# Feed-forward part: transposes of the next group's tiles behind blocks 0, 2, 4, 6, statistics behind blocks 1, 3, 5, 7

**Trace summary.** How to read it: one execution, slowest core, us unless ns; L and a number is a source line. 1 busy time by engine, 2 the same in 40 slices (tenths; PEclk the granted TensorE clock), 3 DMA queues, 4 the chain that set the end, 5 groups by cost and what they waited for, 6 DMA issues and landing times. The chain is left out here.

```text
span 2916.5 us, 69132 instructions
## 1 busy us (share of the span) xinstructions
PE 2607.1 (89%) x23879; PEld 2247.8 (77%) x23879; DVE 1523.9 (52%) x3435; ACT 1342.8 (46%) x3112; POOL 913.9 (31%) x1973
## 2 busy tenths in 40 slices
PE   8699899998699999986888888888888878999998
PEld 5577777777498888875777777777777757999997
DVE  5477777777556666663333333333333344555555
ACT  1577777777533333324444444444444434333332
POOL 2355555555333343330111111111111122232322
PEclk9799999999799999996756565666666669999999
DMA  6000000000200010000000000000000011111110
GB/s 215 19 17 15 16 17 15 15 15 19 82 19 19 19 26 18 19 22 24 12 9 11 9 10 10 9 11 9 9 11 9 11 49 53 39 48 35 42 43 34
DMA packets 66266, 79.28 MB, mean 27 GB/s; under 512 B 7578, under 2 KB 62950, under 8 KB 66172
## 3 DMA queue, kind: packets, MB, share of 16 engines
q1 hardware_dynamic: 65596, 77.45, 9.2%
q10 hardware_dynamic: 576, 0.59, 0.1%
HBM read 63.86 MB, written 14.16 MB: 27 GB/s over the span
## 5 line engine op out<-in xcount | busy, mean ns | idle before, releaser
L1221 DVE CAST mg_h_hi<-mg_hid 128x512 fp32r<-128x512 f32 x288 | 143.4, 498 | 382.8 <-ACT mg_hid L1261 382.1
L1287 PE MATMUL mg_yp<-mlp_w_hi,mg_h_hi 128*128 128x288 f32 x1152 | 340.2, 295 | 0.0
L1288 PE MATMUL mg_yp<-mlp_w_lo,mg_h_hi 128*128 128x288 f32 x1152 | 340.1, 295 | 0.0
L1289 PE MATMUL mg_yp<-mlp_w_hi,mg_h_lo 128*128 128x288 f32 x1152 | 339.5, 295 | 0.0
L578 POOL TENSOR_TENSOR at_x_lo<-at_xs,at_x_hi 128x256 fp32r<-128x256 f32 x128 | 93.2, 728 | 725.4 <-ACT at_x_rest L738 725.4
L644 DVE TENSOR_TENSOR at_xs<-at_tp,adapt 128x384 f32<-128x384 f32 x128 | 71.4, 558 | 452.6 <-PE at_tp L853 452.1
L127 PE MATMUL at_qp<-att_wqkv_rest,at_x_rest 100*128 100x432 f32 x256 | 131.5, 514 | 191.3 <-ACT at_vals L747 119.1
L1261 ACT ACTIVATE mg_hid<-mg_hp 128x512 f32<-128x512 f32 x288 | 164.3, 589 | 227.7 <-PE mg_hp L1278 227.2
L1168 POOL TENSOR_TENSOR mg_x_lo<-mg_xs,mg_x_hi 128x256 fp32r<-128x256 f32 x128 | 94.6, 739 | 515.1 <-ACT mg_x_rest L1248 515.1
L937 PEld LDWEIGHTS at_sp<-at_kT,at_qT 18*64 18x64 f32 x8192 | 190.6, 173 | 79.9 <-issue 77.6
L1247 ACT ACTIVATE mg_x_hi<-mg_xs 128x256 fp32r<-128x256 f32 x128 | 53.5, 418 | 417.1 <-DVE mg_xs L1202 416.6
(11 more groups left out here) (175 smaller groups left out, 6448.1 us busy)
## 6 DMA issues: line engine op xcount, KB each, us to landing
at_gate<-gate SPq DMA_DIRECT2D x256, 72.0 KB, 2.6
mg_gate<-gate SPq DMA_DIRECT2D x64, 288.0 KB, 4.3
x<-in_x SPq DMA_DIRECT2D x8, 1152.0 KB, 13.3
out_x<-x SPq DMA_DIRECT2D x16, 576.0 KB, 3.1
att_wqkv_rest<-qkv_rows SPq DMA_DIRECT2D x256, 6.8 KB
mod_wm<-in_mod_w SPq DMA_DIRECT2D x4, 864.0 KB
mw_raw<-in_fc_w SPq DMA_DIRECT2D x6, 432.0 KB, 8.3
mw_raw<-in_fc_w SPq DMA_DIRECT2D x4, 576.0 KB, 5.0
```

The lines of the kernel that those rows point to most:

```text
L1287: pe.matmul(dst, h_hi[:, r, cols], w2_hi[:, m, :], start=(m == 0), stop=False)
L1288: pe.matmul(dst, h_hi[:, r, cols], w2_lo[:, m, :], start=False, stop=False)
L1289: last = pe.matmul(dst, h_lo[:, r, cols], w2_hi[:, m, :], start=False, stop=(m == MT - 1))
```

**Old kernel.**

- median of 3 runs: 2912.69 us (2909.61 to 2932.24)
- profiled execution, its own time: 2918.24 us
- profiled execution, span: 2916.5 us
- PE busy: 2607.1 us (89%)
- DVE busy: 1523.9 us (52%)
- ACT busy: 1342.8 us (46%)
- POOL busy: 913.9 us (31%)

**Computes.**

```
xn2 = _ln(x) * (1 + sc_mlp[:, None, :]) + sh_mlp[:, None, :]
h = jax.nn.gelu(xn2 @ w1 + b1, approximate=True)     # 288 -> 1152
x = x + g_mlp[:, None, :] * (h @ w2 + b2)            # 1152 -> 288
...                                                  # layer 1 has the same form
```

**Patch.** The two lists that say behind which block the four tiles of the next group are prepared, and behind which block the statistics of the four finished tiles are taken (layer 0 only), each move forward by one block. All engines read the same lists. `update` stays behind block 1 (`m == LAG - 1`).

```
-        PREP = (1, 3, 5, 7)
-        STAT = (2, 4, 6, 8)
+        PREP = (0, 2, 4, 6)
+        STAT = (1, 3, 5, 7)
```

**Estimate beforehand.** TensorE was taken to bound the feed-forward part; removing 15 waits at 0.8 us would win 12 us at most, 8.5 us at least, with little or no new wait: forecast 2904 us, range 2893 to 2917.

**After the run.** The kernel needs nearly the same time, 0.39% less.

| | before | after |
|---|---|---|
| median | 2917.40 us (22 runs, 2906.93 to 2934.33) | 2906.47 us (22 runs, 2897.32 to 2921.47) |
| ratio, 95% interval | | 0.9961 (0.9943 to 0.9978) |
| profiled execution: own time, span | 2918.24 us, 2916.5 us | 2902.64 us, 2900.9 us |

A forecast was written before the change was run, and what follows sets the result against it.

The forecast's parts named there:

- TensorE is the bound, and its one idle place between groups is the first inner matmul of a group: Layer 0's feed-forward part: matmuls run back to back, except a wait for GpSimd's low part of the fourth tile, 8.5 us.
- The size: Layer 0's group starts: 15 starts at 0.8 us at most, 12 us, and 8.5 us at least, would be won.
- In layer 1 there is nothing to win: Layer 1's group starts: the trace shows no such wait between groups, so no gain was expected there.
- The cause: Fourth tile's chain through VectorE, ScalarE and GpSimd: one block more, at least 1.71 us, exceeds the 0.8 us missing.
- The new cost behind block 0: ScalarE's tile work precedes block 1's GELU, delaying VectorE's update; slack left between 0.8 us and about zero, little or no wait.
- The way to the slower side: Block 1's GELU comes 1.5 us late, not 0.5; 30 groups each wait 0.7 us for the update, giving 2925 us.

**Why the prediction came out near, and which steps were off.**

The time forecast, 2904 us with a range of 2893 to 2917 us, holds the measured 2906.47 us, and 9 us of gain were forecast where the ratio 0.9961 makes it 11 us. Part of that nearness is luck: the groups gave 14.3 us, above the 12 us that the prediction allowed at most, and the total shows less of it. In what follows a group is four tiles of the feed-forward part (16 groups in a layer), a block one of its nine parts of the inner features (0 to 8); behind each inner product VectorE splits the block's GELU into high and low part, and while a group is worked, the four tiles of the next are prepared. Step by step:

- **TensorE is the bound, and its one idle place between groups is the first inner matmul of a group: right.** With the change that wait, 8.5 us in 11 rows, is 0, and the groups of layer 0 take 12.5 us less (424.01 for 436.49 us, from group 1's start to group 15's).
- **The size: short, and wrong in both factors.** The prediction took 15 group starts at 0.8 us, the idle time of the row, for at most 12 us. Only groups 4 to 15 waited, 12 starts, and each period fell by about 1.05 us (31.3 to 30.3 us): the row leaves out that a matmul otherwise starts before the one in front of it ends (0.13 us behind the start of one that takes 0.30 us), and that the matmul behind the gap is longer (0.49 us for 0.40). The two errors nearly cancel in layer 0 (12.5 us).
- **"In layer 1 there is nothing to win": missed.** The periods there fell from 30.42 to 30.28 us, 1.8 us in all. No row of waits showed it; the first matmul of a group, at 0.47 to 0.50 us for 0.40 us, did.
- **The cause was left short.** The prediction said that the chain VectorE, ScalarE, GpSimd lacks time behind block 7 and gets one block more. The main cause of the measured gain is one step earlier: in layer 0 VectorE was late for the last tile, because the statistics of the third finished tile (for the next layer's norm), 1.1 us behind block 6, delayed its split of block 7. With those statistics alone moved to behind block 5 and no tile moved, the wait went as well, and the groups took 10.8 us less of the change's 14.3. To the chain as the prediction had it, too long for its block, is left the rest, 1.7 to 1.8 us in each layer; in layer 1, which takes no statistics, the last tile alone moved up gave back 0.9 us of it, and the remainder isn't traced to a step. With the last tile alone moved up, only about half went (6.6 us less), because GpSimd's part then stood behind its step on those statistics, and block 6 was late, its GELU standing behind ScalarE's part of the third tile. With all four tiles moved and the statistics left, the whole 14.2 us went.
- **The new cost behind block 0: right.** The prediction left between 0.8 us and nothing as slack for the update, VectorE's taking of the last group's sum out of PSUM, before TensorE needs the place again. The rows after, VectorE's first addition and TensorE's first outer matmul that needs it:

```profile
1048.80 1.54 DVE L1210 TENSOR_TENSOR mg_upd<-mg_yp,mlp_b 128x288 f32<-128x288 f32 x4
...
1049.46 0.30 PE L1287 MATMUL mg_yp<-mlp_w_hi,mg_h_hi 128*128 128x288 f32 x1
```

  One of four additions is 0.39 us, so the first ends at about 1049.2, and 0.27 us are left of 1.07. TensorE reaches that outer matmul 0.33 us earlier behind block 1's inner product, as no transposes stand between, and the update starts 0.47 us later behind it, as the GELU of block 1 now stands behind ScalarE's work on the first tile. No wait came. The way to the slower side, an update 0.7 us late in every group, didn't happen.
- **Not considered: the order across engines.** With the statistics alone moved to behind blocks 1, 3, 5, 7 the kernel took 2925.13 us against 2912.47 us (ratio 1.0057): VectorE then waits 3.24 us for GpSimd's additions, and TensorE 1.2 us in each of 14 groups for the split of block 2. That the statistics move doesn't harm the change as a whole is owed to the tiles that move with it.
- **Not considered: the clock behind layer 0.** The groups take 14.3 us less in the profiles; the total took 11 us less in one comparison and 0.9981 (0.9955 to 1.0006) of before in another. The executions spread over 2897 to 2921 us, and a large part of that goes with the clock that the attention part between the layers gets: about 20 us lie between its two courses. Whether the change itself shifts the clock isn't settled.

**What to carry to other kernels.**

When a wait names an engine, follow the chain back on every engine's own list to the step that was late because of program order; here GpSimd ended last, and statistics on VectorE, two steps earlier in its list, were the main reason. When steps on several engines stand at numbered places, moving one list alone can put its step behind another list's step on some other engine, so write down the order on each engine for both lists before moving one, those engines included whose order is fixed. And for a gain of some tenths of a per cent measure the distance between equal points of the repeated stage in the trace: the sum of 14 group periods came out within 0.2 us in two profiles of the same kernel (424.01 and 423.94 us; 425.69 and 425.86 us), where the total spread over 20 us and more.

**What the hardware showed.**

- VectorE's product of two SBUF tensors took 753 ns while GpSimd added in SBUF, and 450 ns without; its 128x512 subtraction of two SBUF tensors took 1.18 us and 0.69 us. The statistics, which read one SBUF tensor, took 0.45 us beside GpSimd's additions (at 1052.96, after the change) and 0.45 us with GpSimd idle (at 1070.44, before it). The Trainium skill, "SBUF — State Buffer", section "Who interferes with whom", says that a VectorE instruction with two SBUF inputs contends with a GpSimd instruction that reads SBUF, and that one with at most one SBUF input, outside the two-port modes, doesn't; these traces agree on both.
- In the attention part behind layer 0 the same instructions got a mean granted clock of 0.68 to 0.71 or of 0.56 to 0.57 over 140 us, from levels of 1.2 and 2.4 GHz (0.50 and 1.00), and both came up in two profiles of one kernel (0.56 and 0.70); the part between the layers' groups took 1122 to 1130 us in the one case and 1143 to 1146 us in the other, some 20 us apart, more than the change.
- An idle row in front of a matmul understated the loss: 0.79 us idle stood for 1.07 us of the group's period, and in layer 1 0.14 us of each period was lost with no idle row at all.
